# First attention stage of a fused kernel: f32 products in main and rest parts, centring folded into the weights and tokens

### What does this kernel compute?

```python
def _L0_attn_ref(x, g_ln, W_q, W_k, W_v, W_g, W_r, xl_u, xl_v, W_o):
    x_tilde = x * rsqrt(mean(square(x), -1) + 1e-06) * g_ln
    q = x_tilde @ W_q / tau
    k, v = x_tilde @ W_k, x_tilde @ W_v
    xl_r = sinusoid_embs(T, D) @ W_r
    scores = einsum('bik,bjk->bij', q + xl_u, k) + rel_shift(einsum('bik,jk->bij', q + xl_v, xl_r))
    w = softmax(scores - 1e30 * logical_not(tril))
    wv = (w @ v) * silu(x_tilde @ W_g)
    return wv @ W_o

x = _layernorm(x + _L0_attn_ref(x, ...))
x = _layernorm(x + _L0_ffn_ref(x, ...))      # two layers, not touched
```

### Which lines change?

The f32 products of the scores, queries and gates become three products of `float32r` operands: main part by main part, rest by main, and main by rest. The main part is a copy to `float32r`, the rest the difference from it; ScalarE, VectorE and GpSimd form them. W_o loses its row mean and the tokens lose theirs (by GpSimd) ahead of the output product, and the tokens are added there by sixteen products with an identity, so that the centring product, the transposes of the raw tokens and the VectorE addition go. The order of tails and heads at the border of two batches is new: steps 6 and 7 of the second chunk move into the next batch. In the prologue the loads are reordered, the seeding of semaphores is shared among engines, the small bias additions become two instructions, and GpSimd's preparation of the later layers is spread over the batches. Cut to its core:

```diff
+        bmat_main = sb("bmat_main", [P, 3, P], F32R, sa)
+        bmat_rest = sb("bmat_rest", [P, 3, P], F32R, sa)
+        with ExitStack() as whole:
+            KEYF = sb("KEYF", [P, T], stack=whole)
+        KEY_rest = sb("KEY_rest", [P, T], F32R, sa)
+        KEY_main = sb("KEY_main", [P, T], F32R, sa)
+        QA_main = sb("QA_main", [P, T], F32R, sa)
+        QA_rest = sb("QA_rest", [P, T], F32R, sa)
+        QB_main = sb("QB_main", [P, T], F32R, sa)
+        with ExitStack() as whole:
+            m1 = sb("m1", [P, T], stack=whole)
+        QB_rest = sb("QB_rest", [P, T], F32R, sa)
...
+                def squares(b):
+                    pool.wait_ge(x_in, 16 + b * 16)
+                    pool.wait_ge(qb_r, FIRST + b * NC)
+                    nc.gpsimd.tensor_tensor(xsq, xin[:], xin[:], ALU.mult).then_inc(xsq_d, 1)
...
+                def centred_tokens(b):
+                    pool.wait_ge(mean_r, FIRST + 1 + b)
+                    pool.wait_ge(res_mm, FIRST + b * NC)
+                    nc.gpsimd.tensor_tensor(xc[:], xin[:], xmn[:, 1, :].unsqueeze(2).to_broadcast([P, NT, D]),
+                                            ALU.subtract).then_inc(xcf_r, 1)
+                    pool.wait_ge(xcf_r, FIRST + 1 + b)
+                    nc.gpsimd.tensor_copy(xc_main[:], xc[:]).then_inc(xcm_r, 1)
+                    pool.wait_ge(xcm_r, FIRST + 1 + b)
+                    nc.gpsimd.tensor_tensor(xc_rest[:], xc[:], xc_main[:].bitcast(F32),
+                                            ALU.subtract).then_inc(xc_r, 1)
+
+                def rest_of_positions(k, b):
+                    s = PIECES[k]
+                    pool.wait_ge(qbm_r, FIRST + k + 1 + b * 3)
+                    nc.gpsimd.tensor_tensor(QB_rest[:, s], m1[:, s], QB_main[:, s].bitcast(F32),
+                                            ALU.subtract).then_inc(qbr_r, 1)
...
+                def first_weights():
+                    pool.wait_ge(s_key, 16)
+                    nc.gpsimd.tensor_copy(KEY_main[:], KEYF[:]).then_inc(s_own, 1)
+                    pool.wait_ge(s_own, 1)
+                    nc.gpsimd.tensor_tensor(KEY_rest[:], KEYF[:], KEY_main[:].bitcast(F32), ALU.subtract).then_inc(s_split, 1)
+                    pool.wait_ge(s_weights, 16 * len(weight_loads))
+                    pool.wait_ge(s_maps, 16 * len(map_loads))
+                    g = vecs[:, 0:1].to_broadcast([P, V])
+                    nc.gpsimd.tensor_tensor(wg[:], wg[:], g, ALU.mult).then_inc(s_own, 1)
+                    nc.gpsimd.tensor_tensor(wv[:], wv[:], g, ALU.mult).then_inc(s_split, 1)
+                    pool.wait_ge(s_own, 2)
+                    nc.gpsimd.tensor_copy(wg_main[:], wg[:]).then_inc(s_own, 1)
+                    pool.wait_ge(s_own, 3)
...
+                def centred_outputs():
+                    pool.wait_ge(s_dve, 2)
+                    nc.gpsimd.tensor_tensor(woa[:], woa[:], wmn[:, 1, :].unsqueeze(2).to_broadcast([P, VC, D]),
+                                            ALU.subtract).then_inc(s_split, 1)
...
+                rest_of_positions(0, 1)
+                rest_of_positions(1, 1)
+                rstd(1, 0)
+                rest_of_positions(2, 1)
+                centred_tokens(1)
+                split_wqkv(0)
+                squares(2)
...
-                    if k == 5:
-                        act.wait_ge(cen_mm, n + 1)
+                    if k == 4:
+                        act.wait_ge(res_mm, FIRST + c + 1 + b * NC)
+                        nc.scalar.activation(ysq, bank, ACT.Square).then_inc(yc_r, 1)
                         nc.scalar.activation(yc[:], bank, ACT.Copy).then_inc(yc_r, 1)
-                        nc.scalar.activation(ysq[:], bank, ACT.Square).then_inc(yc_r, 1)
 
...
+                def main_of_positions(k, b):
+                    act.wait_ge(qb_r, FIRST + k // 2 + 1 + b * NC)
+                    nc.scalar.activation(QB_main[:, PIECES[k]], m1[:, PIECES[k]], ACT.Copy).then_inc(qbm_r, 1)
+
+                def heads(b):
+                    content_queries(b)
+                    main_of_positions(0, b)
+                    main_of_positions(1, b)
...
-                    nc.vector.tensor_scalar(p, p, r, None, ALU.mult).then_inc(p_r, 1)
+                    nc.vector.tensor_tensor(p, p, r.to_broadcast([P, P * (i + 1)]), ALU.mult).then_inc(p_r, 1)
...
+                def rest_of_xT(b):
                     for c in range(NC):
                         s = slice(c * CH, (c + 1) * CH)
-                        nc.vector.tensor_tensor(QB[:, s], m1[:, s], m2[:, s], ALU.add).then_inc(qb_r, 1)
+                        dve.wait_ge(xt_r, FIRST + 1 + c + b * NC)
+                        nc.vector.tensor_tensor(XT_rest[:, s], ps[:, c, :], XT_main[:, s].bitcast(F32),
...
+                def rest_of_content(b):
+                    dve.wait_ge(qa_r, FIRST + 1 + b)
+                    for c in range(NC):
+                        s = slice(c * CH, (c + 1) * CH)
+                        nc.vector.scalar_tensor_tensor(QA_rest[:, s], ps[:, 2 + c, :], cvec[:, 0:1], QA_main[:, s].bitcast(F32),
+                                                       ALU.add, ALU.subtract).then_inc(qar_r, 1)
+
...
+                def heads(b):
+                    rotate(0, b)
+                    rotate(1, b)
+                    position_queries(0, b)
+                    rest_of_content(b)
+                    position_queries(1, b)
+                    rowmax(0, b)
...
-                for l in range(L):
-                    for j in range(6):
-                        m = HCH[j % 3][1]
-                        nc.vector.tensor_tensor(c1[0:m, l, j:j + 1], ps[0:m, 7, 6 * l + j:6 * l + j + 1],
...
+                nc.vector.tensor_reduce(wmn[:, 0, :], woa[:], AX.X, ALU.add).then_inc(s_dve, 1)
+                dve.wait_ge(s_dve, 1)
+                nc.vector.tensor_scalar(wmn[:, 1, :], wmn[:, 0, :], 1.0 / D, None, ALU.mult).then_inc(s_dve, 1)
...
+                        three(bank, wg_main[:, w], wg_rest[:, w], XT_main[:, cs], XT_rest[:, cs]).then_inc(g_mm, 1)
...
-                        pe.wait_ge(gt_r, FIRST + (2 * c + 2) + b * 4)
-                        for m in range(VC):
-                            last = nc.tensor.matmul(bank, woa[:, m, :], gated[:, m, :], start=(m == 0), stop=(m == VC - 1))
-                        last.then_inc(res_mm, 1)
-                    if k == 5:
-                        pe.wait_ge(y_r, n + 1)
-                        nc.tensor.matmul(bank, centre[:], yT[:], start=True, stop=True).then_inc(cen_mm, 1)
+                        pe.wait_ge(xc_r, FIRST + 1 + b)
+                        pe.wait_ge(gt_r, FIRST + (3 if c else 2) + b * 4)
+                        nc.tensor.matmul(bank, woa[:, 0, :], gsb[:, 0, :], start=True, stop=False)
+                        for part in (xc_main, xc_rest):
+                            for s in range(TC):
+                                nc.tensor.matmul(bank[:, s * P:(s + 1) * P], part[:, c * TC + s, :], identr[:],
+                                                 start=False, stop=False)
+                        if c == 1:
+                            pe.wait_ge(gt_r, FIRST + 4 + b * 4)
+                        nc.tensor.matmul(bank, woa[:, 1, :], gsb[:, 1, :], start=False, stop=True).then_inc(res_mm, 1)
...
-                        nc.tensor.matmul(o, QA[:, qs], XT[:, c * CH:c * CH + n], start=True, stop=False)
+                        o, cs = ps[:, 2 * (i % 2) + c, 0:n], slice(c * CH, c * CH + n)
+                        nc.tensor.matmul(o, QA_main[:, qs], XT_main[:, cs], start=True, stop=False)
+                        nc.tensor.matmul(o, QA_main[:, qs], XT_rest[:, cs], start=False, stop=False)
                         diag = c == i // TC
-                        last = nc.tensor.matmul(o, QB[:, qs], KEYF[:, c * CH:c * CH + n], start=False, stop=not diag)
                         if diag:
-                            last = nc.tensor.matmul(o[:, n - P:n], identb[:], causalb[:], start=False, stop=True)
+                            nc.tensor.matmul(o[:, n - P:n], identb[:], causalb[:], start=False, stop=False)
+                        if c == 0 and i == 0:
+                            pe.wait_ge(qar_r, FIRST + 1 + b * NC)
+                        nc.tensor.matmul(o, QA_rest[:, qs], XT_main[:, cs], start=False, stop=False)
+                        if c == 0 and i in (0, 1, TC):
+                            piece = (0, 1, TC).index(i)
+                            pe.wait_ge(qbm_r, FIRST + piece + 1 + b * 3)
+                            pe.wait_ge(qbr_r, FIRST + piece + 1 + b * 3)
+                        nc.tensor.matmul(o, QB_main[:, qs], KEY_main[:, cs], start=False, stop=False)
+                        nc.tensor.matmul(o, QB_main[:, qs], KEY_rest[:, cs], start=False, stop=False)
+                        last = nc.tensor.matmul(o, QB_rest[:, qs], KEY_main[:, cs], start=False, stop=True)
                     last.then_inc(s_mm, 1)
...
```

(186 more changed lines are left out.)

352 lines of the change are left out of this document (173 added, 179 removed).

### What does the profiler show before the change?

The page is one execution under the profiler, slowest core; times in us unless marked ns, Lnnn a source line. Parts: engine busy times, 40 slices in busy tenths (PEclk is TensorE's granted clock), DMA queues, the critical chain, the costliest instruction groups (busy, mean ns, idle before and its releaser), DMA issues.

```text
span 998.6 us, 21362 instructions
## 1 busy us (share of the span) xinstructions
PE 891.7 (89%) x8423; PEld 682.1 (68%) x8423; DVE 693.3 (69%) x1080; ACT 609.0 (61%) x1328; POOL 502.9 (50%) x266
## 2 busy tenths in 40 slices
PE   3898898989789999999987997899999999879772
PEld 2555565646578888888865775788888888756551
DVE  2653535354799999999953447999999999435775
ACT  0233333334377888888865773888888888657550
POOL 0500000132477767767731556777677676315663
PEclk9799999999999999999998999999999999989996
DMA  8100001000011222111110000111221211100001
GB/s 260 54 8 5 18 1 43 1 0 1 22 34 44 45 47 45 41 44 35 34 34 1 22 1 22 33 45 44 52 45 37 45 34 34 33 1 1 22 22 42
DMA packets 29054, 33.77 MB, mean 34 GB/s; under 512 B 6514, under 2 KB 17692, under 8 KB 28700
## 3 DMA queue, kind: packets, MB, share of 16 engines
q1 hardware_dynamic: 26636, 29.51, 12.3%
q10 hardware_dynamic: 2320, 2.88, 0.8%
HBM read 9.05 MB, written 2.10 MB: 11 GB/s over the span
## 4 chain that ended last, share of the span: by engine, by line
PE 75%; DVE 13%; ACT 4%; issue 4%; POOL 2%; DMA 1%; SPq 0%; POOLq 0%; ACTq 0%; DVEq 0%
PE ps L1161 7%; PE ps L1281 6%; PE ps L1248 6%; PE ps L1185 5%; PE ps L1228 5%; PE ps L1152 5%; PE ps L1153 4%; PE ps L1154 4%; PE ps L1212 3%; PE ps L1507 3%; PE ps L649 3%; PE ps L1503 2%; PE ps L1504 2%; PE ps L661 2%; PE ps L625 2%
## 5 line engine op out<-in xcount | busy, mean ns | idle before, releaser
L988 POOL TENSOR_TENSOR qkr<-rc,rs 128x1024 f32<-128x1024 f32 x64 | 152.3, 2380 | 117.8 <-DVE qkn L1106 116.1
L990 POOL TENSOR_TENSOR rn<-ss,mhalf 128x16 f32<-128x16 f32 x64 | 186.4, 2913 | 28.4 <-DVE ss L1128 27.6
L1015 ACT ACTIVATE prb<-ps,nmx 128x128 f32<-128x128 f32 x512 | 138.9, 391 | 1.0 <-DVE nmx L1077 1.0
L1007 ACT ACTIVATE pT<-ps 128x512 f32<-128x512 f32 x128 | 77.8, 608 | 68.7 <-PE ps L1161 68.7
L1092 DVE TENSOR_TENSOR rc<-ps,tcos 128x1024 f32<-128x1024 f32 x64 | 78.3, 1224 | 27.8 <-PE ps L1154 27.6
L1152 PE MATMUL ps<-wqkv_main,hT_rest 128*128 128x512 f32 x192 | 89.2, 465 | 3.6 <-ACT sq L1047 3.6
L1077 DVE TENSOR_REDUCE nmx<-ps 128x4 f32<-128x512 f32 x128 | 82.2, 684 | 11.5 <-PE ps L1185 11.5
L1106 DVE TENSOR_TENSOR qkn<-qkr,rn 128x1024 f32<-128x1024 f32 x64 | 85.6, 1338 | 5.3 <-POOL rn L990 5.1
L1161 PE MATMUL ps<-ident,prb 128*128 128x128 f32 x512 | 84.4, 288 | 2.4 <-ACT oT L1029 1.4
L364 ACT ACTIVATE prob<-ps,nmax 128x128 f32<-128x128 f32 (+7 forms) x32 | 23.7, 742 | 96.5 <-DVE nmax L459 96.5
L1098 DVE TENSOR_TENSOR rs<-ps,tsin 128x512 f32<-128x512 f32 x128 | 81.8, 681 | 0.0
(11 more groups left out here) (165 smaller groups left out, 2161.2 us busy)
## 6 DMA issues: line engine op xcount, KB each, us to landing
VA<-VB SPq DMA_DIRECT2D x128, 130.0 KB, 2.3
hT<-XS SPq DMA_DIRECT2D x32, 128.0 KB, 2.3
out<-VB SPq DMA_DIRECT2D x8, 256.0 KB, 2.3
XS<-in_L_ffn_wqkv SPq DMA_DIRECT2D x2, 768.0 KB, 4.1
xin<-in_L_attn_x SPq DMA_DIRECT2D x3, 512.0 KB, 4.1
rel_q<-in_c_rel ACTq DMA_DIRECT2D x1, 1024.0 KB, 7.7
XS<-in_c_rot SPq DMA_DIRECT2D x1, 1024.0 KB
w<-in_L_ffn_w SPq DMA_DIRECT2D x2, 341.0 KB
```

Of the source, the lines that this page charges most:

```text
L988: nc.gpsimd.tensor_tensor(qkr[:], rc[:], rs[:], ALU.add).then_inc(add_r, 1)
L990: nc.gpsimd.tensor_tensor(rn16[:, j % 2, :], ss16[:, j % 2, :], mhalf[:], ALU.pow).then_inc(rn_r, 1)
L1015: last = nc.scalar.activation(prb[:, j % 2, k, :], ps[:, BS + f, h * P:(h + 1) * P], ACT.Exp, bias=nmx[:, k:k + 1])
```

### How long did it take before?

| | before |
|---|---|
| time, median of 3 | 994.9 us (993.26 to 997.66) |
| profiled execution: time, span | 1000.35 us, 998.6 us |
| granted TensorE clock, mean | 0.969 of full speed |
| busy: TensorE, VectorE, ScalarE, GpSimd | 89%, 69%, 61%, 50% of the span |
| TensorE busy in 50 to 100, 100 to 150, 150 to 200, 200 to 250 us | 44.9, 45.6, 45.0, 45.8 us |
| chain that ended last | 75% TensorE, 13% VectorE, 4% ScalarE, 4% issue, 2% GpSimd |

### What was expected?

The prediction took TensorE to set the pace in the first attention. From 994.9 us it took 26 us of TensorE work and 6 us of prologue, added 4.5 us for borders, giving 967; it predicted 968 us, between 953 and 985.

### What happened to the run time?

Run time went down by 2.7%.

The changed kernel took 970.5 us (median of four runs, 966.02 to 972.94), the kernel before beside it 996.28 us: a ratio of 0.973 (95% interval 0.966 to 0.979). A second set of runs of both, shown with the experiments, gave 0.968 (0.963 to 0.974). The profiled execution took 968.91 us, its span is 967.0 us. The profiled execution of the kernel before took 1000.35 us, 4 us above its median, so the two traces lie 31.6 us apart where the medians lie 25.8 us apart.

A forecast was written before the change was run, and what follows sets the result against it.

The forecast's parts named there:

- 26 us of TensorE work in four batches: First attention: fewer and cheaper TensorE products save a net 6.5 us a batch, 26 us in four.
- TensorE sets the pace: First attention: TensorE is the limiting engine, busy 45 to 46 us of each 50 between 50 and 250 us.
- Three cheap products for one f32 product: Scores, queries and gates: 0.69 instead of 0.86 us per 512 columns, 28 units, 4.8 us saved a batch.
- Centring and raw transposes: Each batch: two centring products (1.7 us) and the transposes of the raw tokens (0.9 us) go.
- The sixteen products with the identity: Each batch: sixteen added main and rest products of 128 columns cost 0.9 us, priced at a quarter of 0.23 us each.
- The border: Between batches: a longer chain of copies and rest parts, with less tail work to fill TensorE, loses 1.5 us at each of three.
- The last batch: Fourth batch of the first attention: counted like the others, a net gain of 6.5 us.
- The prologue: Before the batches: less VectorE work and a shorter scaling save 6 us.
- The bias additions and the split of w2: Prologue: twelve small bias additions and the w2 split leave VectorE (0.88, 0.66 and 1.37 us), part of the 6 us.
- The 2.90 us scaling quoted for 256 columns: Prologue: this VectorE scaling should shrink as GpSimd's splits come later, part of the 6 us.
- The strongest way to slower: 128-column products no cheaper than f32 (4.5 us a batch), 5 us more waiting, no prologue gain: about 1,006 us; slower 0.05.

### Why the time came out near the forecast, and which steps did not hold

The forecast was 968 us from 995, by 26 us of TensorE work in four batches and 6 us of prologue, less 4.5 us for longer borders. The measured time was 970.5 us, at a ratio of 0.973 and in a second set 0.968. The sum held by luck, as errors cancelled. For the first three batches with their borders 15 us were forecast (three times 6.5 less 1.5 us) and the traces gave 26.3; the last batch was forecast to gain 6.5 us and gained 0.4.

**Main cause.** TensorE sets the pace of the first attention, and it got less work per batch and it is idle less. In a batch at full granted clock the time went from 57.0 to 48.0 us. TensorE's work fell by 5.2 us (51.4 to 46.2) and its idle time by 3.7 us (5.5 to 1.8). The first three batches gave 8.0, 9.4 and 8.9 us, 26.3 of the 31.6 us between the traces, and a first exponential that came at 25.6 instead of 32.2 us gave 6.6. The medians lie 25.8 us apart. Of the work the cheap products and the centring were tried by themselves; the new order was tried only in part, and the prologue not by itself.

- **TensorE sets the pace.** Right. It was busy for 90% of such a batch before and 96% after. When only the two centring products were taken out of the old kernel, 2.0 us of work, its batch became 2.3 us shorter.
- **Three cheap products for one f32 product, 4.8 us a batch.** Right in kind, too large. With f32 products put back into the changed kernel the work rose by 3.5 us a batch and the batch by 2.5 to 2.8 us; in all 977.1 us, a ratio of 0.977 to the kernel before, where the changed kernel has 0.973 and 0.968. The intervals touch or overlap, so the size comes from the traces. The forecast priced all columns like a piece of 512, where three products at 0.23 us stand against 0.86 us. The scores below the diagonal have pieces of 128 columns, and there three at 0.11 to 0.12 us cost more than the f32 product's 0.22 us. The Trainium skill, "FP8 and Floating Point Precision", section TensorE Precision Notes, says that a true f32 product makes four passes through the array; the 0.86 us against 0.23 us of this case, 3.7 times, agree.
- **Centring and raw transposes.** The removal was sized about rightly (1.7 and 0.9 us): with only the centring products out, the old kernel's third batch had 2.0 us less work. The sixteen products with the identity that replace the transposes were put at 0.9 us and took 1.7 us, eight in 0.84 us. All TensorE terms together were forecast as 6.5 us a batch and measured as 5.2. The price of narrow products is about the difference: a batch has 28 of them at 128 columns, 12 in the scores and 16 with the identity, and 0.05 us more for each is an estimated 1.4 us. The single parts (3.5, 2.0 and 0.9 less 1.7 us) add up to 4.7 us only; the remaining 0.5 us is not placed.
- **The border, forecast as a loss of 1.5 us each.** This is the step that failed, in its sign. The forecast followed the longer chain of copies and rest parts and did not ask where TensorE would be meanwhile. It had value, query and output products to do, and its waits of a batch went from 5.6 to 1.9 us. Three runs bear on the reason. TensorE's idle time in the third batch stayed low with f32 products put back (1.2 us), and stayed high in the old kernel with the centring products alone taken out (5.2 us) or with the norm's last two steps alone deferred (5.0 us). So the cheap products were not needed for it, and neither of the two moves in the old kernel brought it alone. By elimination the rest of the change is left: where the gates, the queries and the next batch's transposes are issued, and the raw transposes and the VectorE addition that went. With the norm's last two steps put back at the border, behind the output product, the changed kernel took 986.8 us (ratio 0.987): TensorE stood still between the output product, the square, the variance and the power, the second and third batch grew by 4.7 and 5.3 us, and the granted clock fell from 1.00 to 0.97 and 0.95. The old order had products of the next batch between these steps, so this run does not tell what the old order cost. With the same two steps deferred in the old kernel, only 0.6% was won (996.6 beside 1,002.7 us, ratio 0.991 to 0.997), in a trace where the first scores then waited 1.2 us for the rotated queries and the gates waited as before. How the 3.7 us divide among these was not tried.
- **The last batch, forecast to gain 6.5 us like the others.** It gained 0.4 us in the first trace, and in a second trace of the changed kernel it took 76.3 us, 3.3 us more than before. It is woven with steps of the next stage that run on VectorE and GpSimd, and the change put GpSimd's power behind one of them:

```profile
PE ps L774 <- POOL yrs L347: 8.9, 2, 7.0
```

  That is TensorE's wait in the changed kernel's last batch, 7.0 us of it in one piece; from 237 to 247 us it was busy for 3.0 us and its clock was granted at 0.68. With the power moved ahead again the longest wait fell to 1.9 us and the batch took 70.7 us instead of 72.7 and 76.3, but the ratio, 0.968 (0.964 to 0.972), is not distinct from the changed kernel's. TensorE does not set the pace there, so most of the wait seems to have stood beside work of VectorE and GpSimd that the batch needed in any case.
- **The prologue, forecast as 6 us.** The size was right, the reasons were not. The bias additions and the split of w2 come after the first exponential, so they could not bring it forward, and TensorE now waits 7.0 us in the first batch, from 25.7 to 32.7 us, for the last bias load, where in the kernel before these products began at 31.2 us without a wait. That is as much as the earlier start had won; no run took this wait out, so what it hides stays open. The 2.90 us scaling quoted for 256 columns was the one of 384. The first exponential came earlier since the maps' transposes began at 9.7 instead of 12.1 us and the queries took 5.5 instead of 7.4 us, and the steps between these followed each other 2.4 us faster in all; with f32 products it came at 27.5 us, so 2.0 of the 6.6 us belong to the cheap products. No run took the other changes of the prologue out.
- **The strongest way to slower**, products of 128 columns at no less than f32 speed and 5 us more waiting a batch, did not come about: such a product takes 0.11 us, half the f32 one of 0.22 us, and the waits shrank. One wait of that kind did come: GpSimd's subtraction of the tokens' mean seems to hold up one scaling of VectorE in the second, third and fourth batch, and TensorE waits 0.9 us for that scaling.

### What carries over to other kernels?

Split a chain-lengthening change into work and idle time of the pacing engine, per period, before giving it a sign: a longer chain costs nothing while that engine has other work queued ahead of the wait. Price a set of products by their actual widths, as narrow ones stop getting cheaper. And do not multiply a gain by all repetitions, when one of them (here the last batch) is woven with work that another engine paces. When loads are reordered, look also for the engine that waits for the one now last.

### What did the runs show of the hardware?

Idle gaps of TensorE can cost more than their length. With the norm's steps put back at the border, TensorE stood still for 1.2 and 1.3 us between 84.3 and 87.8 us, and from 88 to 92 us it was busy throughout at a granted clock of 0.62, where the changed kernel has 1.00 in the same stretch. Over the second batch, the third and the first 35 us of the last the clock was 0.97, 0.95 and 0.87, against 1.00 in the changed kernel, and the same products took 2.0 us more in the second and 2.8 us more in the third batch. In the changed kernel's own last batch, just after the 7.0 us wait, a product of 512 columns took 0.43 us in place of 0.23: the lower of the two levels, 1.2 of 2.4 GHz.

VectorE's scaling of the probabilities can be held up by GpSimd. Early in the changed kernel's first batch, GpSimd and VectorE (start, duration, instruction):

```profile
27.98 1.89 POOL L331 TENSOR_TENSOR xc<-xin,xmn 128x1024 f32<-128x1024 f32 x1
```

```profile
28.07 2.09 DVE L581 TENSOR_TENSOR prob<-prob,pinv 128x256 f32<-128x256 f32 x1
```

The scaling of 256 columns ended at 30.16 us, 0.3 us after GpSimd's instruction at 29.87; the other three of this width took 0.42 us each. The Trainium skill, "SBUF — State Buffer", section "Summary: rules for kernel authors", says that a VectorE operation with two SBUF inputs and a GpSimd operation that reads SBUF block each other until the first is finished; this pair agrees.

The change made this a cost of three batches. The same subtraction on GpSimd, which takes the mean from the tokens, now meets the scaling of 384 columns in the second, third and fourth batch. That scaling in the first batch, where another GpSimd instruction ends beside it, and in the third, where the subtraction runs from 138.00 to 139.90 us:

```profile
40.07 0.60 DVE L581 TENSOR_TENSOR prob<-prob,pinv 128x384 f32<-128x384 f32 x1
138.40 1.91 DVE L581 TENSOR_TENSOR prob<-prob,pinv 128x384 f32<-128x384 f32 x1
```

TensorE then waits 0.89 us for it, half of the 1.8 us for which it is still idle in that batch. The kernel before scales with another instruction, 0.42 us at this place with GpSimd idle, and that one was held up too beside GpSimd: 2.89 us for 384 columns in its first batch. With GpSimd idle the new instruction is the slower one, 1.09 against 0.69 us for 896 columns. No run moved the subtraction away from the scaling, so the hold-up is read from these pairs, not shown by an experiment.
